# Grouping the first loads of a fused graph and expert kernel by blocks of rows instead of by quarters of partitions

## The diff under test

Rows of adj for tiles 0 to 3, and x for the sums in all tiles, are loaded in another grouping. Before, one transfer brought one quarter of the columns for all rows of a part or tile to 32 partitions; a tile is four such transfers (per part). Now one transfer brings 32 whole rows (128 KB) to all 128 partitions: 16 transfers for a tile. x of a tile comes in two transfers of 128 KB to 128 partitions in place of four of 64 KB to 32. Of the loads that two queues share, SyncE issues the odd blocks and ScalarE the even ones. Tiles 4 to 15 keep the four transfers of 512 KB. The counts on the semaphores follow.

```diff
-        def load_first_rows(queue, t, quarters, part):
-            n = ROW_PARTS[t]
-            rows, size = TN // n, RB // n * QC
-            src = adj[0, t * TN + part * rows:t * TN + (part + 1) * rows, :] \
-                .rearrange("(k i) (q c) -> q i k c", i=32, q=Q)
-            for q in quarters:
-                dst = raw[32 * q:32 * q + 32, t, part * size:(part + 1) * size].rearrange("p (k c) -> p k c", c=QC)
-                queue.dma_start(dst, src[q]).then_inc(s_raw_first[t][part], 16)
-
-        def load_x_quarters(queue, t, quarters):
-
-            src = x[t // 2].rearrange("(q a j b) d -> q j a (b d)", q=Q, j=32, b=2)
-            a = slice(HB // 2 * (t % 2), HB // 2 * (t % 2) + HB // 2)
-            for q in quarters:
-                dst = x_perm[32 * q:32 * q + 32, half(t), :].rearrange("p (a b) d -> p a (b d)", b=2)
-                queue.dma_start(dst, src[q][:, a]).then_inc(s_xp[t % 2], 16)
+        def load_blocks(queue, t, blocks, done):
+
+            for k in blocks:
+                row = t % 2 * TN + 32 * k
+                src = adj[t // 2, row:row + 32, :].rearrange("i (q c) -> q i c", q=Q)
+                dst = raw[:, t % 2, k * QC:(k + 1) * QC]
+                queue.dma_start(dst, src).then_inc(done, 16)
+
+        def load_first_rows(queue, t, share, part):
+
+            n = RB // ROW_PARTS[t]
+            load_blocks(queue, t, range(part * n + share, (part + 1) * n, 2), s_raw_first[t][part])
+
+        def load_x_pairs(queue, t, pairs):
+
+
+            src = x[t // 2].rearrange("(q a j b) d -> a q j (b d)", q=Q, j=32, b=2)
+            for a in pairs:
+                a += HB // 2 * (t % 2)
+                dst = x_perm[:, 2 * a:2 * a + 2, :].rearrange("p b d -> p (b d)")
+                queue.dma_start(dst, src[a]).then_inc(s_xp[t % 2], 16)
...
-                load_x_quarters(sp, t, (2, 3) if t < 2 else range(Q))
+                load_x_pairs(sp, t, (1,) if t < 2 else range(2))
...
                 if t < F32_TILES:
                     for part in range(ROW_PARTS[t]):
-                        load_first_rows(sp, t, (2, 3), part)
+                        load_first_rows(sp, t, 1, part)
                 else:
-                    load_adj(sp, t, (2, 3) if t == F32_TILES else range(Q))
+                    if t < 4:
+                        load_blocks(sp, t, range(1, RB, 2) if t == F32_TILES else range(RB), s_raw[t % 2])
+                    else:
+                        load_adj(sp, t)
...
             for t in range(F32_TILES):
-                load_x_quarters(act, t, (0, 1))
+                load_x_pairs(act, t, (0,))
             for part in range(ROW_PARTS[0]):
-                load_first_rows(act, 0, (0, 1), part)
+                load_first_rows(act, 0, 0, part)
             load_biases(act)
             for part in range(ROW_PARTS[1]):
-                load_first_rows(act, 1, (0, 1), part)
+                load_first_rows(act, 1, 0, part)
             load_e1(act)
             load_e2(act)
             act.wait_ge(s_tp, MB)
-            load_adj(act, 2, (0, 1))
+            load_blocks(act, 2, range(0, RB, 2), s_raw[0])
             weight_high(0)
```

More of the change, by code:

```diff
@@ L242, in then, with load_adj @@
                 self.engine.wait_ge(self.semaphore, self.base + self.n)
-        def load_adj(queue, t, quarters):
+        def load_adj(queue, t):
             b, h = t // 2, t % 2
             src = adj[b, h * TN:(h + 1) * TN, :].rearrange("(k i) (q c) -> q i k c", i=32, q=Q)
-            for q in quarters:
+            for q in range(Q):
                 dst = raw[32 * q:32 * q + 32, h, 0:RB * QC].rearrange("p (k c) -> p k c", c=QC)
                 queue.dma_start(dst, src[q]).then_inc(s_raw[h], 16)
-        def load_first_rows(queue, t, quarters, part):
-            n = ROW_PARTS[t]
-            rows, size = TN // n, RB // n * QC
-            src = adj[0, t * TN + part * rows:t * TN + (part + 1) * rows, :] \
-                .rearrange("(k i) (q c) -> q i k c", i=32, q=Q)
-            for q in quarters:
-                dst = raw[32 * q:32 * q + 32, t, part * size:(part + 1) * size].rearrange("p (k c) -> p k c", c=QC)
-                queue.dma_start(dst, src[q]).then_inc(s_raw_first[t][part], 16)
-        def load_x_quarters(queue, t, quarters):
-            src = x[t // 2].rearrange("(q a j b) d -> q j a (b d)", q=Q, j=32, b=2)
-            a = slice(HB // 2 * (t % 2), HB // 2 * (t % 2) + HB // 2)
-            for q in quarters:
-                dst = x_perm[32 * q:32 * q + 32, half(t), :].rearrange("p (a b) d -> p a (b d)", b=2)
-                queue.dma_start(dst, src[q][:, a]).then_inc(s_xp[t % 2], 16)
+        def load_blocks(queue, t, blocks, done):
[13 more added lines that the diff above has]
+                queue.dma_start(dst, src[a]).then_inc(s_xp[t % 2], 16)
         def load_biases(queue):
@@ L444, in add_diagonal @@
                     for part in ((0,), (1, 2, 3))[i]:
-                        pool.wait_ge(s_raw_first[0][part], 16 * Q)
+                        pool.wait_ge(s_raw_first[0][part], 16 * RB // ROW_PARTS[0])
                         diagonal(0, part // 2, part % 2 * HB, part % 2 * HB + HB)
                 elif t == 1:
-                    pool.wait_ge(s_raw_first[1][i], 16 * Q)
+                    pool.wait_ge(s_raw_first[1][i], 16 * RB // ROW_PARTS[1])
                     diagonal(1, i, 0, MB)
                 else:
-                    pool.wait_ge(s_raw[t % 2], t // 2 * (16 * Q))
+                    pool.wait_ge(s_raw[t % 2], 16 * RB + (t // 2 - 1) * (16 * Q))
                     diagonal(t, i, 0, MB)
@@ L588, in ln1_stats @@
             def ln1_stats(t):
-                dve.wait_ge(s_xp[t % 2], (t // 2 + 1) * (16 * Q))
+                dve.wait_ge(s_xp[t % 2], (t // 2 + 1) * (16 * 2))
                 steps = Steps(dve, s_ln1, t * LN_STEPS)
```

## The program it belongs to

```python
h = layernorm(x)
h = (1 + eps) * h + einsum('bnm,bmd->bnd', adj, h)     # the sums over neighbours
x = x + relu(h @ W1 + b1) @ W2 + b2
f = layernorm(x)
g = top-two weights of softmax(relu(f @ rw1 + rb1) @ rw2 + rb2), renormalised by a softmax
h1 = relu(f @ ew1[e] + eb1[e]); h2 = relu(h1 @ ew2[e] + eb2[e]); o = h2 @ ew3[e] + eb3[e]
out = x + sum over the two chosen e of g[e] * o
```

## The kernel as it stood

| | |
|---|---|
| median of 3 runs | 445.25 us (442.65 to 445.86) |
| the profiled execution, its own time | 443.32 us |
| its span | 441.5 us |
| TensorE busy | 419.2 us, 95% of the span |
| VectorE, ScalarE, GpSimd busy | 79%, 72%, 69% |
| moved by DMA | 74.57 MB, mean 169 GB/s |

### Its profile

One profiled execution on the slowest core, in us unless ns is written; L12 is line 12 of the kernel. 1 busy time (PEld: TensorE's weight loads), 2 busy tenths in 40 slices (PEclk: granted clock), 3 DMA queues, 4 the chain that ended last, 5 costly groups with the idle time before them and its releaser, 6 DMA issues.

```text
span 441.5 us, 8039 instructions
## 1 busy us (share of the span) xinstructions
PE 419.2 (95%) x2482; PEld 364.4 (83%) x2482; DVE 350.6 (79%) x1034; ACT 319.3 (72%) x751; POOL 306.0 (69%) x266
## 2 busy tenths in 40 slices
PE   6678969999999999999999999999999999999996
PEld 6666647888888889888888889888888889887886
DVE  5646969988897989898897988898897987656743
ACT  0047977797879788797969789697969786566551
POOL 2137997997987969696987969696987957512221
PEclk9959999999999999999999999999999999999999
DMA  7998969949768785969676786859676242141451
GB/s 219 276 250 160 212 134 228 215 150 202 211 150 194 187 191 167 183 179 207 194 163 180 181 168 189 194 172 209 199 157 162 99 102 97 31 145 32 143 182 42
DMA packets 72103, 74.57 MB, mean 169 GB/s; under 512 B 9544, under 2 KB 65628, under 8 KB 72060
## 3 DMA queue, kind: packets, MB, share of 16 engines
q1 hardware_dynamic: 66834, 69.85, 64.2%
q10 hardware_dynamic: 5226, 4.21, 3.9%
HBM read 69.25 MB, written 4.78 MB: 168 GB/s over the span
## 4 chain that ended last, share of the span: by engine, by line
PE 84%; SPq 5%; POOL 4%; DMA 3%; ACT 3%; DVE 1%; issue 1%; ACTq 0%
PE bank L1149 20%; PE bank L1042 18%; PE bank L1044 17%; PE bank L1043 17%; PE bank L1089 6%; DMA x_perm<-x 3%; PE bank L1112 3%; SPq L266 2%; PE bank L1096 2%; POOL adj_lo L463 2%; PE bank L1158 1%; SPq L258 1%; POOL h1e_lo L470 1%; PE bank L1058 1%; SPq L367 1%
## 5 line engine op out<-in xcount | busy, mean ns | idle before, releaser
L463 POOL TENSOR_TENSOR adj_lo<-adjT,adj_hi 128x512 fp32r<-128x512 f32 x112 | 144.3, 1299 | 12.1 <-ACT adj_hi L835 11.9
L470 POOL TENSOR_TENSOR h1e_lo<-h1e,h1e_hi 128x512 fp32r<-128x512 f32 x48 | 63.0, 1313 | 79.5 <-ACT h1e L945 79.5
L1149 PE MATMUL bank<-e_sb,h2e 128*128 128x128 f32 x768 | 99.4, 276 | 0.0
L944 ACT ACTIVATE h1e_hi<-bank,bias_cols 128x512 fp32r<-128x512 f32 x96 | 65.7, 684 | 45.8 <-PE bank L1044 45.4
L1149 PEld LDWEIGHTS bank<-e_sb,h2e 128*128 128x128 f32 x768 | 94.3, 192 | 3.2
L662 DVE SCALAR_TENSOR_TENSOR h2e<-bank,neg_eb,gate_all 128x512 f32<-128x512 f32 x96 | 70.6, 736 | 13.3 <-DMA gate_all<-gate_rows 8.0
L580 DVE STREAM_TRANSPOSE adjT<-raw 128x512 f32<-128x512 f32 x112 | 73.8, 685 | 3.3 <-POOL adj_lo L463 3.3
L835 ACT ACTIVATE adj_hi<-adjT 128x512 fp32r<-128x512 f32 x112 | 68.3, 628 | 0.0
L945 ACT ACTIVATE h1e<-bank,bias_cols 128x512 f32<-128x512 f32 x96 | 65.5, 683 | 0.0
L1042 PE MATMUL bank<-adj_hi,xn_lo 128*128 128x512 f32 x112 | 46.8, 418 | 3.7 <-POOL adj_lo L463 3.5
L652 DVE TENSOR_TENSOR h1e_lo<-h1e,h1e_hi 128x512 fp32r<-128x512 f32 x48 | 41.4, 863 | 7.1 <-ACT h1e L945 6.9
(11 more groups left out here) (119 smaller groups left out, 808.1 us busy)
## 6 DMA issues: line engine op xcount, KB each, us to landing
raw<-adj SPq DMA_DIRECT2D x54, 512.0 KB, 9.2
gate_all<-gate_rows SPq DMA_DIRECT2D x48, 512.0 KB, 5.5
x<-x SPq DMA_DIRECT2D x16, 256.0 KB, 2.8
y_out<-y SPq DMA_DIRECT2D x16, 256.0 KB, 5.8
x_perm<-x SPq DMA_DIRECT2D x60, 64.0 KB, 3.1
raw<-adj ACTq DMA_DIRECT2D x8, 128.0 KB, 5.0
raw<-adj SPq DMA_DIRECT2D x8, 128.0 KB, 5.4
raw<-adj ACTq DMA_DIRECT2D x4, 256.0 KB, 8.1
```

Of the source, the lines that this page charges most:

```text
L463: nc.gpsimd.tensor_tensor(adj_lo[:, n % SLOTS, :], adjT[:, n % RING, :], adj_hi[:, n % SLOTS, :].bitcast(F32), ALU.subtract).then_inc(s_ad ...
L470: nc.gpsimd.tensor_tensor(h1e_lo[:, e % 2, :], h1e[:, e % 2, :], h1e_hi[:, e % 2, :].bitcast(F32), ALU.subtract).then_inc(s_h1lo["pool"], 1)
L944: nc.scalar.activation(h1e_hi[:, e % 2, :], z1[e % 2][:, :], ACT.Relu, bias=eb1_col[:, e:e + 1])
L1149: last = mm(acc[:, n], h2e[:, e % 2, n], e3_sb[:, e, :], start=(e == 0 and k == 0), stop=False, skip_group_check=True)
```

## Measured

Run time went up by 12.6%.

The changed kernel takes 500.7 us (500.02 to 501.43) beside 445.56 us of the kernel before in the same comparison: the ratio is 1.1263, 95% interval 1.1204 to 1.1321. It is slower by 55 us. The forecast of 443 us, range 439 to 447, was wrong.

The account below looks back on a forecast made before the run. TensorE was taken to set the time over most of the span, the loads in the first 50 us. Gains of 0.8 and about 1.5 us from 445.25, 2.3 us less, gave 443 us, range 439 to 447.

Parts of the forecast that it names:

- Bytes and the 1 KB pieces stay the same; only the grouping and the number of issues change: In the first 50 us, where loads decide TensorE's start: the premise that nothing else about the loads changes; no size.
- whole-width transfers: At x of tile 3: these transfers and a slightly earlier issue may bring 0.5 to 2 us.
- Issues of 0.46 us each: Cost per issue on the queues: two replace four for early x; ScalarE's eight for tile 2 take 3.7 us.
- its strongest way to a slower kernel: ScalarE's eight tile 2 issues wait 1.9 us each, conversion comes some 3 us later, time 448 us; no separate chance.
- The start: Rows of tile 0 are issued 0.9 us earlier, so TensorE's first sums start about 0.8 us before 12.24.
- The full DMA engines: At x of tile 3, share 1.17 at 237 GB/s: mostly the bytes ahead of it decide its landing.
- The issues of tile 3's rows: Sixteen issues replace four from 42.68, about 5.5 us more in a queue with slack; counted as 0.
- the stretch that the forecast spoke of: The first 50 us, where loads decide when TensorE can start and continue; the change was to act there.
- a wait for the conversion: TensorE waits 4.19 us for ScalarE to issue tile 2 and convert the sums; no loss counted there.

## Afterwards

### Why the prediction was wrong

**The main cause.** The change made the kernel 55 us slower (500.7 us beside 445.56) because each transfer in the new grouping keeps only about 4 of the 16 DMA engines busy. The source pattern of a changed transfer is [4, 32, 256]: 4 quarters, 32 rows, 256 elements. While the first rows load, the DMA share is 0.27, as much as 4.3 engines' work, and the rate is 96 GB/s, where the kernel before had 1.01 and 326 GB/s. With the transfers written so that the first dimension of the source is 16, of the same size and to the same 128 partitions, the kernel took 444.4 us, ratio 0.9961 (0.9923 to 0.9999), at a share of 1.09 and 351 GB/s. With 8 it took 458.5 us, in one execution, at 0.62 and 212 GB/s. The median piece of 1 KB took 46 ns in all of them, and with 4, 8 and 16 there were 4.3, 8.6 and 17.0 open at a time. The traces don't say which engine carries which piece; that few engines work is read from these counts. The runs with 8 and 16 also read memory in another order and put the pieces on other partitions, so their sums are of other numbers: they measure the time, and no run has the new grouping with both the right layout and all engines.

By the Trainium skill, page "DMA: Bandwidth & Descriptors", section "Why a DMA increments its semaphore by 16 and not by 1", the number of engines is the largest one up to 16 that divides the slowest dimension of both access patterns. The traces with 4, 8, 16 and 32 agree with it: 96, 212, 351 and 326 GB/s.

**The step that failed: "Bytes and the 1 KB pieces stay the same; only the grouping and the number of issues change".** Bytes and pieces did stay the same. What failed is the "only": the order of the dimensions in the source changed too, from 32 rows first to 4 quarters first, and with it the number of engines that share the work fell, from 15.7 pieces open at a time to 4.3. The forecast read the diff as a matter of the destination ("whole-width transfers"), where 128 partitions look better than 32, and did not look at the first dimension on the other side.

**Issues of 0.46 us each.** This cost was read from transfers that run on all engines. In the changed kernel the queues back up, and an issue took about 2.3 us with two queues at work and 1.2 us with one. ScalarE's eight issues for tile 2 took 19.8 us in place of 3.86 for two. The issues ahead of them were long too, so they began 10.4 us after TensorE had finished tile 0, and not 2.8 us before as in the kernel before. TensorE's wait for the converted sums, which stands behind them, rose by both together (15.9 and 13.2 us) from 4.2 to 33.3 us. That is 29 of the 55 us. With the rows of tiles 2 and 3 put back to the old transfers, and all else changed, ScalarE's issues for tile 2 took 5.3 us and this wait was 19.1 us, which bears the split out. The forecast named this wait as its strongest way to a slower kernel and put it at some 3 us later. Its own figures give 11.3 us and not 3: eight issues of 1.9 us are 15.2 us, where the two before took 3.86. Even with a first dimension of 16 the eight issues took 5.35 us and not 3.7, and TensorE waited 5.7 us.

**The start.** Forecast: first sums 0.8 us earlier than 12.24. Measured: 19.23, since the first rows reached GpSimd at 15.95 in place of 8.70. With a first dimension of 16 the first sums start at 11.76, 0.5 us earlier: there that term had the right sign.

**The full DMA engines.** Forecast: the engines are full, so mostly the bytes ahead decide when x of tile 3 lands. The kernel before bears that out, at a share of 1.17 and 237 GB/s from 25 to 31 us. It turned around: after the change they are mostly idle, with a share of 0.33 over the first 120 us.

**The issues of tile 3's rows.** Forecast: about 5.5 us more (5.3 by its own figures), hidden in slack. Sixteen of them took 19.3 us, and TensorE then waited 9.8 us for rows split into high and low halves, where such waits came to 3.5 us before.

**What was right.** TensorE's last 379 us are untouched (373.2 us busy beside 372.7), and the loss lies in the stretch that the forecast spoke of. With a first dimension of 16 the total came near the forecast: 2.3 us were expected, which is a ratio of 0.995, and 0.9961 was measured. That says little for the forecast's terms, as the interval reaches from 0.9923 to 0.9999 and two of them came out otherwise: 0.5 us at the start in place of 0.8, and a wait for the conversion that grew by 1.5 us in place of 0. With only x in such transfers the ratio was 0.9934 (0.9905 to 0.9963).

**Which part costs what.** With only x loaded the new way the kernel took 459.17 us, 3.0% over the kernel before, though x is 1 MB of the first 9. The first rows reached GpSimd at 16.90 in place of 8.70, though they were loaded as before. With x written with a first dimension of 16 it was 8.62, and the kernel took 443.84 us. How x delays the rows is not shown: from 6 to 12 us the DMA share was 1.08, but 245 GB/s passed in place of 326, and a median piece took 63 ns in place of 46. With only the rows loaded the new way it took 495.0 us, and with the rows of tiles 2 and 3 put back 484.3 us, in one execution each. The parts don't add up: x cost 13 us alone and about 6 us on top of the rows. How long x alone should hold up the rows was not worked out.

### What to carry to other kernels

Before regrouping a load, write down the first dimension of the source and of the destination as the transfer sees them, and keep both at a multiple of 16. That follows from the rule of the Trainium skill cited above; 16 and 32 were measured here. 128 partitions on the destination do not help if the source begins with 4. A low DMA share together with long issues and late landings pointed here to idle engines, not to bandwidth: the share times 16 came to 4.3 with a first dimension of 4, and to 9.9 with 8. A few narrow transfers also held up wide ones behind them, so a small load can cost far more than its bytes.

### What the runs showed that was not expected

Loading only x with a source that begins with 4, for the first four tiles 1 MB in eight transfers of 128 KB, cost the kernel 13 us while everything else stayed wide; 4 MB of rows put back to the old transfers, out of the fully changed kernel, gave back only 16 us. Also, the length of an issue was not fixed: the same 128 KB took 0.43 to 0.65 us on SyncE in the kernel before and 2.3 us after. The eight issues for tile 2 alone held up ScalarE's own computing by 16 us.
